# Bias features stacked in four groups of 32 partitions, and three norms scaled on ScalarE, in a four-layer transformer kernel

**Profile.** One profiled execution on the slowest core, in us unless ns is written; L12 is line 12 of the kernel. 1 busy time (PEld: TensorE's weight loads), 2 busy tenths in 40 slices (PEclk: granted clock), 3 DMA queues, 4 the chain that ended last, 5 costly groups with the idle time before them and its releaser, 6 DMA issues.

```text
span 3739.9 us, 66447 instructions
## 1 busy us (share of the span) xinstructions
PE 3581.6 (96%) x24699; PEld 2094.2 (56%) x24699; DVE 2840.0 (76%) x5615; ACT 2347.0 (63%) x4045; POOL 476.7 (13%) x534
## 2 busy tenths in 40 slices
PE   5999999999999998999999997899999999999999
PEld 3555555555555544565655655355555555555555
DVE  6787878878787776777777766578787777778784
ACT  4666666666666646666666652566666666666664
POOL 2000000000000023223233221000000000000000
PEclk9999999999999998999999997899999999999999
DMA  1000000000000000000000000000000000000000
GB/s 50 8 9 11 10 9 11 9 8 13 7 8 10 7 14 7 16 12 16 16 13 14 11 16 3 20 8 10 8 13 9 8 12 8 9 11 8 7 10 15
DMA packets 43784, 43.19 MB, mean 12 GB/s; under 512 B 16226, under 2 KB 30442, under 8 KB 43210
## 3 DMA queue, kind: packets, MB, share of 16 engines
q1 hardware_dynamic: 43466, 38.95, 3.4%
HBM read 36.45 MB, written 1.69 MB: 10 GB/s over the span
## 4 chain that ended last, share of the span: by engine, by line
PE 87%; DVE 6%; ACT 2%; issue 2%; SPq 1%; DMA 1%; POOL 1%; DVEq 0%; POOLq 0%
PE ps L607 83%; DVE over L1452 1%; PE ps L978 1%; DVE wexp L1452 1%; PE ps L989 1%; SPq L522 1%; DMA auxQ<-mrow 1%; DVE V L1360 1%; PE ps L914 0%; DVE stats L1348 0%; ACT over L1150 0%; PE ps L1015 0%; ACT wexp L1150 0%; SPq L478 0%; DVE acc L1429 0%
## 5 line engine op out<-in xcount | busy, mean ns | idle before, releaser
L1429 DVE TENSOR_TENSOR acc<-acc,work 128x1024 f32<-128x1024 f32 (+2 forms) x1152 | 1390.3, 1207 | 63.6 <-ACT work L1135 19.1
L607 PE MATMUL ps<-work,V 128*64 128x512 f32 (+3 forms) x5376 | 1233.0, 579 | 0.0
L607 PE MATMUL ps<-Qh,Kh 64*128 64x512 f32 (+3 forms) x2688 | 865.3, 483 | 22.9 <-DMA auxQ<-mrow 9.6
L1132 ACT ACTIVATE work<-ps 128x512 f32<-128x512 f32 (+1 forms) x1344 | 791.5, 589 | 92.0 <-PE ps L607 87.1
L1452 DVE CUSTOM_DVE_ANT_0 over<-ps,over,mpart 128x512 f32<-128x512 f32 (+3 forms) x642 | 423.2, 697 | 498.3 <-PE ps L607 490.1
L1135 ACT ACTIVATE work<-ps 128x512 f32<-128x512 f32 (+1 forms) x1344 | 797.6, 593 | 0.0
L607 PEld LDWEIGHTS ps<-work,V 128*64 128x64 f32 x5376 | 448.8, 137 | 541.5 <-issue 444.3
L607 PE MATMUL ps<-Qh,Kl 64*128 64x512 f32 (+3 forms) x2688 | 734.0, 388 | 0.0
L607 PE MATMUL ps<-Ql,Kh 64*128 64x512 f32 (+3 forms) x2688 | 729.1, 384 | 0.0
L607 PE MATMUL ps<-auxQ,auxK 64*128 64x512 bf16 (+3 forms) x2688 | 721.8, 381 | 0.0
L1117 ACT ACTIVATE over<-ps 128x1024 f32<-128x1024 f32 (+1 forms) x321 | 315.9, 984 | 575.6 <-PE ps L607 575.6
(11 more groups left out here) (193 smaller groups left out, 2908.6 us busy)
## 6 DMA issues: line engine op xcount, KB each, us to landing
rden<-inverse_sums SPq DMA_DIRECT2D x186, 128.0 KB, 2.9
auxQ<-mrow SPq DMA_DIRECT2D x384, 1.0 KB
wqk<-in_wqk SPq DMA_DIRECT2D x24, 128.0 KB, 2.4
dcomp<-rden SPq DMA_DIRECT2D x186, 2.0 KB
wv<-in_wv SPq DMA_DIRECT2D x24, 64.0 KB, 2.2
inverse_sums<-rcomp SPq DMA_DIRECT2D x93, 4.0 KB, 1.3
work<-in_mlp_w SPq DMA_DIRECT2D x1, 1024.0 KB
work<-in_c_aux SPq DMA_DIRECT2D x1, 1024.0 KB, 4.7
```

Source lines behind the costliest of these rows:

```text
L607: return pe.matmul(o, w, m, start=start, stop=stop, skip_group_check=True)
L1132: act.activation(work[:, 2 * e, q0:CH], ps[:, b, q0:CH], ACT.Exp, scale=L.scale)\
L1429: dve.tensor_tensor(o, o, work[:, slots[two]:slots[two] + 2, q0:CH], ALU.add).then_inc(s["acc_ready"], 1)
```

**Timings so far.**

- time, median of 3 runs: 3741.59 us (3740.0 to 3746.48)
- the profiled execution's own time: 3741.66 us
- its span in the trace: 3739.9 us
- granted TensorE clock, mean of the span: 0.984
- busy: PE, DVE, ACT, POOL: 96%, 76%, 63%, 13%
- PE busy and granted clock, 2280 to 2310 us: 16.5 of 30 us; 0.69, 0.50, 0.50 in its three tenths
- DVE busy, 2280 to 2310 us: 28.8 of 30 us
- PE granted clock, 2340 to 2350 us: 0.76

**Computes.**

```python
def _layernorm(x, axis=-1, eps=1e-05):
    m = jnp.mean(x, axis=axis, keepdims=True)
    v = jnp.var(x, axis=axis, keepdims=True)
    return (x - m) / jnp.sqrt(v + eps)
...
    x = x + _L1_ffn_ref(_layernorm(x, axis=-1), ...)    # block 4: channel mix
    x = x + _L2_attn_ref(_layernorm(x, axis=-1), ...)   # block 5: its softmax weights sum to 1, a product with one 128x128 matrix is left
    x = x + _L2_ffn_ref(_layernorm(x, axis=-1), ...)    # block 6: feed-forward, 128 -> 512 -> 128, ReLU
    x = x + _L3_attn_ref(_layernorm(x, axis=-1), ...)   # block 7: attention with a feature bias
...
# in _L3_attn_ref (16 heads of 64, 5 features of 64 hidden units):
        hmid = gelu(einsum('bnd,fdk->bfnk', x, ext_w1) + ext_b1)
        feature_scores = sigmoid(einsum('bfnk,fk->bfn', hmid, ext_w2) + ext_b2).transpose(0, 2, 1)
        fw = softmax(faw, axis=-1)
        bias = einsum('bnf,hf->bhn', feature_scores, fw)[..., None]
        attn = softmax(dots + bias, axis=-1)
```

**Modification.** Three things. The products with the second feature weights write chunk c to PSUM partitions 32c to 32c+4 of one bank, so that one sigmoid, one product with the head weights (128 rows to 64), one copy, one cast, one subtraction and three stores do what four of each did; the head weights are padded and transposed during the feed-forward block. The normalised tiles ahead of blocks 5, 6 and 7 are written by ScalarE as `rstd * x + shift`, with `shift = -mean * rstd` from VectorE. In the last of these three norms the hidden feature products of a chunk are issued between the transposes, over eight banks.

```diff
...
-        w2m = sb("w2m", [P, 3, NF])
-        w2b = sb("w2b", [P, 3, NF])
-        b2ext = sb("b2ext", [NF, 1])
+        w2m = sb("w2m", [P, 3, FQ])
+        w2b = sb("w2b", [P, 3, FQ])
+        b2ext = sb("b2ext", [P, 1])
         faw = sb("faw", [HEADS, 8])
-        fawT = sb("fawT", [NF, HEADS])
+        fawp = sb("fawp", [HEADS, NC, FQ])
+        fawT = sb("fawT", [P, HEADS, NC])
         brow_dram = nc.dram_tensor("bias_rows", [HEADS, T], F32, kind="Internal").ap()
-        bparts_dram = nc.dram_tensor("bias_parts", [HEADS, 2, T], BF16, kind="Internal").ap()
+        bparts_dram = nc.dram_tensor("bias_parts", [2, HEADS, T], BF16, kind="Internal").ap()
...
-        fs = [acc[0:NF, c // 2, c % 2, :] for c in range(NC)]
-        brow = [(over if c < 2 else oT)[0:HEADS, c % 2, :] for c in range(NC)]
-        bparts = [acc[0:HEADS, c // 2, c % 2, :].bitcast(BF16).rearrange("h (m q) -> h m q", m=2) for c in range(NC)]
+        fs = acc[:, 0, 0, :]
+        brow = over[0:HEADS * NC, 0, :]
+        bparts = acc[0:HEADS * NC, 1, 0, :].bitcast(BF16).rearrange("h (m q) -> h m q", m=2)
...
-                for c in range(NC):
-                    sp.wait_ge(br_ready, c + 1)
-                    sp.dma_start(brow_dram[:, c * CH:(c + 1) * CH], brow[c]).then_inc(br_out, 16)
-                    sp.wait_ge(bp_ready, 2 * c + 2)
-                    sp.dma_start(bparts_dram[:, :, c * CH:(c + 1) * CH], bparts[c]).then_inc(br_out, 16)
-                sp.wait_ge(br_out, 32 * NC)
+                sp.wait_ge(br_ready, 1)
+                sp.dma_start(brow_dram.rearrange("h (c q) -> (h c) q", c=NC), brow).then_inc(br_out, 16)
+                for m in range(2):
+                    sp.wait_ge(bp_ready, m + 1)
+                    sp.dma_start(bparts_dram[m].rearrange("h (c q) -> (h c) q", c=NC), bparts[:, m, :]).then_inc(br_out, 16)
+                sp.wait_ge(br_out, 48)
...
+                    if c == 1 and n == 0:
+                        pe.wait_ge(fw_ready, 1)
+                        pe.transpose(ps[:, 0, 0:HEADS], fawp[:].rearrange("h c f -> h (c f)"), ident[0:HEADS, 0:HEADS])\
+                            .then_inc(fwT_psum, 1)
...
             def features():
 
-                pe.wait_ge(yt_ready, 7 * NC)
-                for c in range(NC):
-                    for m in range(3):
-                        M = P if m < 2 else FH
-                        at_least(pe, ft_ready, 3 * c + m - 5)
-                        pe.matmul(ps[0:M, (3 * c + m) % 6, :], wext[:, m * P:m * P + M], yv[:, c * CH:(c + 1) * CH],
-                                  start=True, stop=True).then_inc(ft_psum, 1)
-                pe.wait_ge(fw_ready, 1)
-                pe.transpose(ps[0:NF, 7, 0:HEADS], faw[:, 0:NF], ident[0:HEADS, 0:HEADS]).then_inc(fwT_psum, 1)
                 pe.wait_ge(fw_ready, 2)
-                for c in range(NC):
-                    pe.wait_ge(ft_ready, 3 * c + 3)
-                    for m in range(3):
-                        M = P if m < 2 else FH
-                        mm = pe.matmul(ps[0:NF, (6 + c) % 8, :], w2b[0:M, m, :], fh[c][m][0:M, :], start=(m == 0), stop=(m == 2))
-                    mm.then_inc(fo_psum, 1)
-                for c in range(NC):
-                    pe.wait_ge(fs_ready, c + 1)
-                    pe.matmul(ps[0:HEADS, 4 + c, :], fawT[:], fs[c], start=True, stop=True).then_inc(br_psum, 1)
+                norm(6, 0)
+                norm(6, 1)
+                hidden_features(0, (0, 1))
+                norm(6, 2)
+                hidden_features(0, (2,))
+                norm(6, 3)
+                for c in range(1, NC):
+                    hidden_features(c, (0, 1, 2))
+                pe.wait_ge(ft_ready, 5)
+                for m in range(3):
+                    M = P if m < 2 else FH
+                    for c in range(NC):
+                        pe.wait_ge(ft_ready, 3 * c + m + 1)
+                        mm = pe.matmul(ps[c * FQ:(c + 1) * FQ, 0, :], w2b[0:M, m, :], fh[c][m][0:M, :],
+                                       start=(m == 0), stop=(m == 2), skip_group_check=True)
+                mm.then_inc(fo_psum, 1)
+                pe.wait_ge(fs_ready, 1)
+                pe.matmul(ps[0:HEADS * NC, 7, :], fawT[:].rearrange("p h c -> p (h c)"), fs, start=True, stop=True)\
+                    .then_inc(br_psum, 1)
+
+            def hidden_features(c, parts):
+
+                pe.wait_ge(yt_ready, 6 * NC + c + 1)
+                for m in parts:
+                    if (4 + 3 * c + m) % 8 == NC - 1:
+                        pe.wait_ge(yt_ready, 7 * NC)
+                    M = P if m < 2 else FH
+                    at_least(pe, ft_ready, 3 * c + m - 7)
+                    pe.matmul(ps[0:M, (4 + 3 * c + m) % 8, :], wext[:, m * P:m * P + M], yv[:, c * CH:(c + 1) * CH],
+                              start=True, stop=True).then_inc(ft_psum, 1)
...
-            for chunk in range(NC):
-                norm(6, chunk)
             features()
...
+            def scaled_norm(k):
+
+                for c in range(NC):
+                    deviations(k, c)
+                    act.wait_ge(shift_ready, (k - 4) * NC + c + 1)
+                    for t in range(c * TPC, (c + 1) * TPC):
+                        act.activation(V[0][:, t, :], x[:, t, :], ACT.Identity, scale=rstd[:, t:t + 1],
+                                       bias=shift[:, t:t + 1]).then_inc(yn_ready, 1)
                     norm(k, c)
...
-            whole_norm(4)
-            whole_norm(5)
+            scaled_norm(4)
+            scaled_norm(5)
...
-            whole_norm(6)
+            scaled_norm(6)
             for c in range(NC):
                 for m in range(3):
                     M = P if m < 2 else FH
                     act.wait_ge(ft_psum, 3 * c + m + 1)
-                    act.activation(fh[c][m][0:M, :], ps[0:M, (3 * c + m) % 6, :], ACT.Gelu, bias=bext[0:M, m:m + 1])\
+                    act.activation(fh[c][m][0:M, :], ps[0:M, (4 + 3 * c + m) % 8, :], ACT.Gelu, bias=bext[0:M, m:m + 1])\
                         .then_inc(ft_ready, 1)
-            for c in range(NC):
-                act.wait_ge(fo_psum, c + 1)
-                act.activation(fs[c], ps[0:NF, (6 + c) % 8, :], ACT.Sigmoid, bias=b2ext[:]).then_inc(fs_ready, 1)
-            for c in range(NC):
-                act.wait_ge(br_psum, c + 1)
-                act.activation(brow[c], ps[0:HEADS, 4 + c, :], ACT.Copy, scale=1.0 / LAYERS[2].scale).then_inc(br_ready, 1)
+            act.wait_ge(fo_psum, 1)
+            act.activation(fs, bank(0), ACT.Sigmoid, bias=b2ext[:]).then_inc(fs_ready, 1)
+            act.wait_ge(br_psum, 1)
+            act.activation(brow, ps[0:HEADS * NC, 7, :], ACT.Copy, scale=1.0 / LAYERS[2].scale).then_inc(br_ready, 1)
             attention(LAYERS[2])
             hidden(1, ACT.Gelu)
...
+            def shifts(k, c):
+
+                ts = slice(c * TPC, (c + 1) * TPC)
+                dve.wait_ge(sd_ready, k * NC + c + 1)
+                link(dve.reciprocal(rstd[:, ts], sd[:, ts]))
+                dve.scalar_tensor_tensor(shift[:, ts], mv[:, ts, 0], -1.0, rstd[:, ts], ALU.mult, ALU.mult)\
+                    .then_inc(shift_ready, 1)
...
-                dve.tensor_scalar(faw[:, 0:NF], faw[:, 0:NF], faw[:, 7:8], None, ALU.mult).then_inc(fw_ready, 1)
+                for c in range(NC):
+                    ins = dve.tensor_scalar(fawp[:, c, 0:NF], faw[:, 0:NF], faw[:, 7:8], None, ALU.mult)
+                ins.then_inc(fw_ready, 1)
...
                 link(dve.tensor_tensor(work[:, 12 + c, :], bank(4 + c), work[:, 8 + c, :], ALU.mult))
+                if c >= 1:
+                    shifts(4, c - 1)
                 xs = x[:, c * TPC:(c + 1) * TPC, :]
                 link(dve.tensor_tensor(xs, xs, work[:, 12 + c, :].rearrange("p (t d) -> p t d", d=D), ALU.add))
                 variances(c)
-                if c >= 1:
-                    norm(4, c - 1)
                 if c == NC - 1:
-                    norm(4, c)
+                    shifts(4, c)
...
                     if after is not None:
+                        if c >= 1:
+                            shifts(after, c - 1)
                         variances(c)
-                        if c >= 1:
-                            norm(after, c - 1)
                 if after is not None:
-                    norm(after, NC - 1)
+                    shifts(after, NC - 1)
 
             def features():
 
+                auxiliary_rows()
+                dve.wait_ge(br_ready, 1)
+                dve.tensor_copy(bparts[:, 0, :], brow).then_inc(bp_ready, 1)
+                dve.wait_ge(bp_ready, 1)
+                dve.tensor_tensor(bparts[:, 1, :], brow, bparts[:, 0, :], ALU.subtract).then_inc(bp_ready, 1)
+
+            def feature_weights():
+
                 dve.wait_ge(fwT_psum, 1)
-                dve.tensor_copy(fawT[:], ps[0:NF, 7, 0:HEADS]).then_inc(fw_ready, 1)
-                auxiliary_rows()
                 for c in range(NC):
```

(30 more changed lines are left out.)

**Forecast.** The chain through VectorE, TensorE's feed-forward block and the feature path up to the attention was taken to bound the time. Gains of 4 + 1.5 + 10 = 15.5 us, taken as 14.5, gave 3727 us, range 3719 to 3736.

**Effect.** The edit hardly moved the run time (-0.34%).

| | before | after |
|---|---|---|
| time, median of 6 runs each | 3744.2 us | 3730.89 us (3728.73 to 3732.45) |
| ratio, 95% interval | | 0.9966 [0.9956, 0.9976] |
| span of the profiled execution | 3739.9 us | 3727.7 us |

A forecast was written before the change was run, and what follows sets the result against it.

The forecast's parts named there:

- The tail: From the last GELU to the attention: 21.8 us before, about 10 us forecast, a gain of 10 us.
- The deduction for the projections: Behind the last GELU: 12 us gain cut to 10, since the projections (6 us) end almost with the load.
- The hidden products and GELUs: Norm ahead of block 7: last transposed chunk about 4 us later, GELUs 9.6 us instead of 15, net 1.5 us gained.
- The norms ahead of blocks 5 and 6: ScalarE rounds of about 3.5 and 3.05 us a chunk; the feed-forward block starts about 4 us earlier.
- 4 + 1.5 + 10 us: Gains summed: norms ahead of blocks 5 and 6, norm ahead of block 7 with the GELUs, and tail; 15.5 us.
- waits not named: Deduction from the whole sum for new short waits: 15.5 us taken as 14.5.

**Why the total was right, and which of its terms were not.**

**The outcome and its cause.** The kernel became 13.3 us faster (3744.2 to 3730.89 us, ratio 0.9966 [0.9956, 0.9976]). All of it comes from the bias features' path: the hidden products issued between the last norm's transposes, the stacked second products, and the short tail behind them. With only that path changed and the norms left on VectorE, the kernel took 0.9961 [0.9946, 0.9976] of its time before, and its attention started 17.1 us earlier in the trace. With only the norms moved to ScalarE it was slower, 1.0012 [1.0003, 1.0022].

Of the 17.1 us, 8.6 are the second feature products: from the last GELU's end to theirs 10.8 us passed before and 2.2 us with the stacked form. With the same stacked products issued chunk by chunk, so that neighbours share a column group, their 24 passes took 11.24 us instead of 2.89, and the kernel was at 0.9995 [0.9986, 1.0005]. 5.7 us come from the hidden products (last GELU 78.3 us behind VectorE's first product of block 4, an event ahead of all the edits, instead of 84.0). By the traces, some 2.7 of these 5.7 us are TensorE's clock, for which the forecast had no term. Before, TensorE was idle for 1.96 us ahead of the last norm's transposes, its granted clock was then 0.50 from 2346 to 2352 us, and the 24 hidden products took 14.18 us; with only the feature path changed, the clock stayed at 1.00 and they took 11.5 us. The other 3 us are hidden products done during the norm; no run separates the new order from the eight banks. 2.8 us come from one sigmoid, head product, copy, split and set of stores in place of four.

**The tail: right in its reason, a little undersized.** The forecast was 10 us from the last GELU to the attention, where 21.8 had passed, less some waiting for the projections: a gain of 10 us. It measured 10.4 us and a gain of 11.4. The reason given, that narrow products in different columns overlap as the 64-column pairs do, is what the exchange of loops showed. One step of it did not come true: the forecast had all but the last group of stacked products done by the last GELU's end, but TensorE was at the hidden products until 2360.4 us in the trace, and the stacked ones ended 2.2 us behind the last GELU. It cost only 0.9 us beyond the sigmoid's table load (1.28 us), which ran meanwhile. The deduction for the projections was not needed: they ended 2.1 us ahead of the bias load.

**The hidden products and GELUs: right in the net, by two misses that cancel.** The forecast had the last norm end about 4 us later and the GELUs run back to back, 9.6 us instead of 15, for a gain of 1.5 us. Measured from the feed-forward products' end, the norm ended 5.0 us later (11.0 instead of 6.0), for its rounds took 3.2 to 3.4 us and not 3. The last GELU came 8.6 us after it instead of 15.0, for eleven GELUs in a row took 6.41 us, 0.58 each from start to start, and not the 0.69 that one lasts. Together a gain of 1.3 us.

**The norms ahead of blocks 5 and 6: the step that failed.** The forecast took ScalarE's round as about 3.5 us a chunk ahead of block 5 and 3.05 ahead of block 6, against 4.65 and 3.35 before, and a gain of 4 us. Most rounds were 4.05 and 3.42 us, and the gain was 1.2 us. Missing were:

- VectorE's write of the variances falls under GpSimd's bias add and took 1.09 us instead of 0.17. With that add cut to 8 columns it took 0.17 us, the round 3.62 us, and the feed-forward block started 1.4 us sooner. Before the change it was VectorE's add to x that ran under the GpSimd add, and it took 1.26 us instead of 0.69.
- Even then the round is over 3.5 us, for the copy, block 5's products on TensorE (2.08 us at a granted clock of 0.50) and the next transposes follow each other. The forecast had only ScalarE's own round.
- The four scalings took 1.65 us and not 4 times 0.37. The forecast took an activation with one operand per partition, which read PSUM; these have two, scale and bias, read SBUF, and last 0.48 us. No run separates the operand from the source. The Trainium skill, ScalarE: Activation LUTs, What ACT_TABLE_LOAD costs, gives 186 ns + 0.833 ns a column and about 93 ns for each such operand, by which an estimate for 128 columns and two of them is 479 ns; the trace's median of 478 ns agrees.
- In the rounds ahead of block 6 ScalarE waited 0.51 us for the shift, not 0.3, and from the last scaling to the copy's start 0.57 us passed, not 0.3, with TensorE at half clock.
- The forecast compared the rounds in the middle of a norm. The last round ahead of block 6 was only 2.19 us before, when VectorE scaled the last tiles while ScalarE still copied the chunk ahead of them, and is 3.35 us now: 1.2 us lost where the sum had a gain. What was gained came at the first copy (6.2 us behind VectorE's first product of block 4 instead of 7.6) and in two rounds ahead of block 5.

**The feed-forward block gave most of the rest back.** The forecast let its start carry through to its end. Counted from VectorE's first product of block 4, it started 1.2 us sooner but ended only 0.3 us sooner. Its first 16 products in the chain of waits, before and then after:

```profile
2311.25 8.52 PE ps L978 x16
```

```profile
2310.92 9.06 PE ps L982 x16
```

In both traces they begin at a granted clock of 0.50; the windows of one microsecond show when that ends (us, length, busy of PE, PEld, DVE, ACT and POOL, clock, DMA). Before:

```profile
2313.00:2314.00 1.00, 1.00 (x2) 0.42 (x2) 0.00 (x0) 0.68 (x1) 0.00 (x0) 0.50 0.00 0
2314.00:2315.00 1.00, 1.00 (x3) 0.31 (x2) 0.00 (x0) 0.35 (x1) 0.00 (x0) 0.78 0.00 0
2315.00:2316.00 1.00, 1.00 (x4) 0.45 (x3) 0.00 (x0) 0.83 (x2) 0.00 (x0) 1.00 0.00 0
```

and after:

```profile
2313.00:2314.00 1.00, 1.00 (x2) 0.34 (x1) 0.00 (x0) 0.35 (x1) 0.00 (x0) 0.50 0.00 0
2314.00:2315.00 1.00, 1.00 (x3) 0.36 (x2) 0.00 (x0) 0.63 (x1) 0.00 (x0) 0.50 0.00 0
2315.00:2316.00 1.00, 1.00 (x4) 0.52 (x3) 0.00 (x0) 0.33 (x2) 0.00 (x0) 0.90 0.00 0
```

The clock came up about 0.8 us later although the block had started 0.3 us earlier on this axis. These products took 0.5 us longer for it; with only the norms changed they took 9.04 us, and with only the feature path changed 8.55 us, so this goes with the norms. The other 0.36 us go with the feature path: the transpose of the head weights, new in this block, took 0.16 us, and the output products behind it 3.77 us instead of 3.57, as they did with only the feature path changed, and did not with only the norms.

**What the sum hid.** The forecast had the norms as neutral, 4 us gained ahead of block 6 and 4 lost ahead of block 7. In the traces they cost 4.1 us beside the new feature path (the attention starts 92.8 against 88.7 us behind VectorE's first product of block 4) and 5.1 us without it. Their place ahead of block 7 is the worst, because TensorE transposes nothing until the feed-forward products end, and then three rounds of root, shift, four scalings, transpose and copy run in series. With the root taken ahead of the copy the attention started 2.1 us sooner.

Counted by stage, the forecast's 4 + 1.5 + 10 us measured 0.3 + 1.3 + 11.4 us up to the attention. That the total lay near the forecast is in part luck: the tail gave 1.4 us more than was booked, 1 us had been taken off for waits not named, and together they cover most of the 3.7 us that the first two norms did not bring.

Not settled by total times are the 4.1 us between the changed kernel and the one with the feature path alone, the 1.9 us of the GpSimd add and the 2.1 us of the root. They are read from traces; for the first, the slower kernel with the norms alone speaks too.

**What to carry to other kernels.**

Small products with few output rows are worth stacking in column groups of 32 when they stand on the chain, but only with an issue order in which neighbours of the same row count lie in different groups: the same 24 passes took 2.89 or 11.24 us. Moving an elementwise step to an idle engine is costed by the round that it makes, from one copy to the next with every wait in series, and not by the busy time that it takes off the other engine. When two parts of a change are read as one sum, check each alone: here, by the traces, one gave 17 us and the other took 4.

**What the runs showed of the hardware that was not expected.**

- A VectorE write of only four columns took 1.09 us under a GpSimd add of 512 columns and ended 0.03 us after it, as against 0.17 us alone: an instruction as small as this can wait out the other one's whole length.
- An activation of 128x128 with scale and bias by partition took 478 ns (median of 48), and with scale alone, read from PSUM, 367 ns.
- The 24 passes in four column groups took 0.12 us each on average, with weight loads of 108 ns (median) that run beside them.
- Between two passes in different column groups, the first with 64 rows and the second with 128, there was no overlap: the second started 0.52 us after the first, at full clock.
- After 1.96 us without a product TensorE's granted clock stood at 0.50 from 2346 to 2352 us, though it was busy throughout from 2347 us on, and 24 hidden products took 14.18 us instead of 11.5.
